# Self-attention and the last stage of a decoder merged into one program block

## The diff under test

The two blocks become one. Work of the last stage is placed in slots of the self-attention: the tables and weights in slots 0 to 6, the first group's recurrence and mixing norm in slots 10 to 19, the first part of the second group's recurrence in slots 16 to 21. Behind the slots every engine follows a written list of the same steps as before, in part in a different order. Buffers of the two parts share memory (the FFN's hidden values lie over the softmax buffers, its gated values and sums over the rotary buffers; others lie over operands of earlier stages), and so do the PSUM banks; waits in the last stage's steps hold them back until the self-attention has left a buffer or bank. To free one bank, transposed queries and keys of a tile now share a bank, and the copy of the queries waits for the spreading of the keys (kB). The weights are converted in place.

```diff
-def self_attention(nc, shared, X, aps, operands, late):
+def self_attention_and_last(nc, shared, X, aps, operands, zero, ternary, cross, out):
...
+        first = sb("first", [P, 4, 4 * D])
+        qkb, m1, m2, qk = (first[:, i, :].rearrange("p (a n) -> p a n", a=2) for i in range(4))
...
+        second = sb("second", [P, 3, 2 * SH * S])
+        diff, ex = (second[:, i, :].rearrange("p (a n) -> p a n", a=2) for i in range(2))
+        exT = second[:, 2, :].rearrange("p (a j n) -> p a j n", a=2, j=HH)
...
+        tr_p, qk_p, qT_p, z_p, v_p, o_p = (pb(n) for n in ("tr_p", "qk_p", "qT_p", "z_p", "v_p", "o_p"))
...
+        zag = first[:, 0, :].rearrange("p (a n) -> p a n", a=2)
+        fsums = first[:, 1, :].rearrange("p (t n) -> p t n", t=ST_TILES)
+        zh = second[:, :, :].rearrange("p a n -> p (a n)").rearrange("p (a f n) -> p a f n", a=2, f=ZT)
...
+        tp, gp, up, rows = [z_p, qk_p], s_p, [v_p, o_p], [tr_p, qT_p]
+        tp_of = lambda g, c: z_p if g == 0 else tp[c]
+        rows_of = lambda use: z_p if use < 2 else rows[use % 2]
...
+            def front(g, c):
+                pe.wait_ge(s["applied"], start(g) + tiles(g))
+                if g == 0 and c > 0:
+                    pe.wait_ge(e["k_ready"], 1)
+                if g == 1:
+                    if c == 0:
+                        pe.wait_ge(e["k_ready"], 2)
+                    else:
+                        pe.wait_ge(s["qkb_ready"], TILES)
+                if g > 1:
+                    pe.wait_ge(e["k_ready"], num(g - 1, c) + 1)
+                    pe.wait_ge(e["xT_ready"], num(g - 2, c) + 1)
+                for t in range(tiles(g)):
+                    ins = nc.tensor.transpose(tp_of(g, c)[:, t * P:(t + 1) * P], X[:, start(g) + t, c * P:(c + 1) * P], shared["ident"][:, :])
+                ins.then_inc(e["xt_full"], 1)
...
+            def rows_free(use):
+                if use == 0:
+                    pe.wait_ge(e["k_ready"], 3)
+                if use == 1:
+                    pe.wait_ge(e["rows_read"], 1)
+                if use == 2:
+                    pe.wait_ge(s["xT_ready"], TILES)
+                    pe.wait_ge(s["oT_ready"], TILES)
+                if use == 3:
+                    pe.wait_ge(s["qT_ready"], TILES)
+                    pe.wait_ge(s["kB_ready"], TILES)
+                if use > 3:
+                    pe.wait_ge(e["rows_read"], use - 1)
...
+                    if n < 2:
+                        if w == 0:
+                            pe.wait_ge(s["exT_ready"], TILES)
+                        elif n == 0:
+                            pe.wait_ge(s["vB_ready"], TILES)
+                            pe.wait_ge(s["sums_ready"], TILES)
+                        else:
+                            pe.wait_ge(s["on_ready"], 2 * TILES)
...
         def _(pe):
...
             for t in range(TILES + LAST_LAG):
                 if t == 1:
                     fold_bias()
+                if t == 12:
+                    front(0, 1)
+                if t == 19:
+                    front(1, 1)
+                    mixed_rows(0, 0)
                 scores(t - 3)
                 values(t - 3)
+                if t == 16:
+                    front(1, 0)
                 transpose_o(t - 5)
+                if t == 10:
+                    front(0, 0)
+                if t == 19:
+                    mixed_rows(0, 1)
                 transpose_qk(t - 2)
                 project_out(t - 5)
                 transpose_x(t)
                 transpose_ex(t - 4)
                 project_qk(t)
                 attend(t - 4)
+            transpose_mixed(0, 0)
+            transpose_mixed(0, 1)
+            gate_up(0, 0)
+            front(2, 0)
+            gate_up(0, 1)
+            gate_up(0, 2)
+            front(2, 1)
+            gate_up(0, 3)
+            mixed_rows(1, 0)
+            mixed_rows(1, 1)
+            gate_up(0, 4)
+            gate_up(0, 5)
+            down(0, 0)
+            transpose_mixed(1, 0)
+            transpose_mixed(1, 1)
+            down(0, 1)
+            gate_up(1, 0)
+            gate_up(1, 1)
+            gate_up(1, 2)
+            front(3, 0)
+            gate_up(1, 3)
+            mixed_rows(2, 0)
+            front(3, 1)
...
         def _(act):
...
-                    act.wait_ge(s["qkT_full"], n + 1)
+                    act.wait_ge(s["kB_ready"], n + 1)
...
             for t in range(TILES + LAST_LAG):
                 keep_oT(t - 5)
+                if t == 12:
+                    cuts(0, 0)
                 keep_xT(t)
+                if t == 18:
+                    keep_k(1, 0)
+                if t == 19:
+                    keep_k(1, 1)
+                exp(t - 3)
                 keep_exT(t - 4)
                 keep_qT(t - 2)
-                exp(t - 3)
+                if t == 13:
+                    exponentials(0, 0)
                 keep_v(t - 2)
+                if t == 10:
+                    keep_k(0, 0)
+                if t == 11:
+                    keep_k(0, 1)
+                if t == 14:
+                    cuts(0, 1)
+                if t == 16:
+                    exponentials(0, 1)
+            cuts(1, 0)
+            exponentials(1, 0)
+            apply_mix(0)
+            keep_x(0, 0)
+            cuts(1, 1)
+            exponentials(1, 1)
+            keep_x(0, 1)
+            nc.scalar.preload_act_table(ACT.Silu)
+            gated(0, 0)
+            gated(0, 1)
+            gated(0, 2)
+            keep_k(2, 0)
+            keep_k(2, 1)
+            gated(0, 3)
+            cuts(2, 0)
+            gated(0, 4)
+            gated(0, 5)
+            nc.scalar.preload_act_table(ACT.Exp)
+            exponentials(2, 0)
+            apply_mix(1)
+            cuts(2, 1)
+            exponentials(2, 1)
+            keep_x(1, 0)
+            nc.scalar.preload_act_table(ACT.Silu)
+            keep_x(1, 1)
+            gated(1, 0)
...
         def _(pool):
...
             for t in range(TILES + LAST_LAG):
-                late.on_pool(pool, t)
+                if t == 4:
+                    down_weights(0)
+                if t == 17:
+                    times_v(0, 1)
+                residual(t - 3)
+                if t == 6:
+                    down_weights(1)
+                turn_cos(t)
+                if t == 13:
+                    times_v(0, 0)
                 norm_scale(t - 5)
-                turn_cos(t)
-                residual(t - 3)
                 rope(t)
+                if t == 18:
+                    mix_scales(0)
+            times_v(1, 0)
+            times_v(1, 1)
+            mix_scales(1)
...
         def _(dve):
...
             for t in range(TILES + LAST_LAG):
                 if t == 2:
                     keep_bias()
-                late.on_vector(dve, t)
                 normalize(t - 5)
+                if t == 0:
+                    decay_table(0)
                 row_max(t - 3)
                 eps(t - 6)
+                if t == 15:
+                    p_scan(0, 0)
+                    weigh(0, 0)
                 subtract_max(t - 3)
+                if t == 11:
+                    log_scan(0, 0)
+                    gaps(0, 0)
+                if t == 13:
+                    log_scan(0, 1)
+                if t == 19:
+                    add_mix(0)
+                if t == 20:
+                    gaps(1, 0)
                 add_residual(t - 5)
+                if t == 17:
+                    q_scan(0, 1)
                 count(t - 5)
+                if t == 4:
+                    gate_weights(1)
+                spread_keys(t - 2)
+                if t == 18:
+                    add_own(0, 1)
+                if t == 19:
+                    log_scan(1, 1)
+                merge(t - 5)
+                if t == 19:
+                    measure_mix(0)
+                turn_sin(t - 1)
+                if t == 0:
+                    decay_table(1)
+                if t == 2:
+                    decay_table(2)
+                if t == 3:
+                    gate_weights(0)
+                if t == 18:
+                    log_scan(1, 0)
+                    back_divide(0, 1)
                 apply(t - 6)
-                spread_keys(t - 2)
-                turn_sin(t - 1)
+                if t == 14:
+                    q_scan(0, 0)
+                if t == 16:
+                    back_divide(0, 0)
                 add_bias(t)
+                if t == 13:
+                    gaps(0, 1)
+                if t == 15:
+                    add_own(0, 0)
+                if t == 16:
+                    back_quotient(0, 0)
                 invert(t - 4)
-                merge(t - 5)
+                if t == 17:
+                    p_scan(0, 1)
+                    weigh(0, 1)
+                if t == 18:
+                    back_quotient(0, 1)
+                if t == 21:
+                    gaps(1, 1)
+            q_scan(1, 0)
+            p_scan(1, 0)
+            weigh(1, 0)
+            add_own(1, 0)
```

(305 more changed lines are left out.)

620 lines of the change are left out of this document (222 added, 398 removed).

## The computation

```python
# x: [32, 64, 256]; _layernorm is (x - mean) / sqrt(var + 1e-5) over the channels
# self-attention, 16 heads of 16 channels, rotary positions, within each sequence of 64
q, k, v = rope(x @ Wq.T + bq), rope(x @ Wk.T + bk), x @ Wv.T + bv
x = _layernorm(x + softmax(q @ k.T / 4) @ v @ Wo.T + bo)
# mixing: a recurrence over the 64 positions of each sequence and channel, k = x, v = ctx
def step(carry, kv_t):
    p, q, o = carry
    no = maximum(o, u + kt); A = exp(o - no); E = exp(u + kt - no)
    y = (A * p + E * vt) / (A * q + E)
    no2 = maximum(w + o, kt); A2 = exp(w + o - no2); E2 = exp(kt - no2)
    return (A2 * p + E2 * vt, A2 * q + E2, no2), y
x = _layernorm(x + y)
# gated FFN, hidden width 704, integer weights with zero point 128
W = (wq - 128.0) * scale[:, None]
out = _layernorm(x + (silu(x @ Wg.T) * (x @ Wu.T)) @ Wd.T)
```

## Where the time went without the edit

| | before |
|---|---|
| device time, median of 3 runs | 1213.39 us (1211.51 to 1214.53) |
| device time of the profiled execution | 1218.79 us |
| span of the profiled execution | 1217.0 us |
| TensorE matmul busy | 1051.8 us (86%) |
| VectorE busy | 808.4 us (66%) |
| ScalarE busy | 657.2 us (54%) |
| GpSimd busy | 335.7 us (28%) |
| mean granted TensorE clock | 0.938 |

### Profiler output for the unedited kernel

One profiled execution on the slowest core, in us unless ns is written; L12 is line 12 of the kernel. 1 busy time (PEld: TensorE's weight loads), 2 busy tenths in 40 slices (PEclk: granted clock), 3 DMA queues, 4 the chain that ended last, 5 costly groups with the idle time before them and its releaser, 6 DMA issues. The chain is left out here.

```text
span 1217.0 us, 19925 instructions
## 1 busy us (share of the span) xinstructions
PE 1051.8 (86%) x6727; PEld 634.4 (52%) x6742; DVE 808.4 (66%) x1771; ACT 657.2 (54%) x1359; POOL 335.7 (28%) x336
## 2 busy tenths in 40 slices
PE   7999999999997999999997698987889771499986
PEld 3564574574563444444443376764566551255464
DVE  3545536526525889999997477874778847889652
ACT  3433433424654888888886266663444423455422
POOL 2422413313312000110010357673344522222110
PEclk9999999999996999999999699997999955599989
DMA  9200000000002000000000400000000001000000
GB/s 360 122 1 0 0 0 0 0 0 0 1 1 78 2 2 2 2 2 2 1 2 1 143 2 1 1 1 1 1 1 2 1 1 35 17 1 26 26 18 18
DMA packets 8613, 26.63 MB, mean 22 GB/s; under 512 B 1616, under 2 KB 2768, under 8 KB 7888
## 3 DMA queue, kind: packets, MB, share of 16 engines
q1 hardware_dynamic: 8384, 25.25, 5.5%
q10 hardware_dynamic: 144, 0.26, 0.1%
HBM read 23.41 MB, written 2.10 MB: 21 GB/s over the span
## 5 line engine op out<-in xcount | busy, mean ns | idle before, releaser
L845 DVE TENSOR_REDUCE b_nmax<-b_sp 128x2 f32<-128x512 f32 x256 | 169.2, 682 | 25.3 <-PE b_sp L683 25.2
L780 ACT ACTIVATE b_pt<-b_tp 128x512 f32<-128x512 f32 x256 | 141.5, 604 | 8.4 <-PE b_tp L705 8.2
L418 ACT COPY a_rot<-a_proj 64x512 f32<-64x512 f32 x80 | 46.6, 582 | 150.7 <-PE a_proj L315 139.3
L509 DVE TENSOR_TENSOR a_t<-a_proj,a_cosT 128x512 f32<-128x512 f32 x80 | 55.1, 688 | 104.5 <-ACT a_rot L419 104.4
L315 PE MATMUL a_proj<-a_xT,a_wq 128*128 (+1 forms) x256 | 119.6, 606 | 3.1 <-DVE a_t L509 3.1
L357 PE MATMUL a_accp<-a_wo,a_og 128*128 128x256 f32 x512 | 116.5, 382 | 0.0
L480 POOL TENSOR_TENSOR a_qr<-a_t 128x512 f32<-128x512 f32 x64 | 81.2, 1268 | 105.1 <-DVE a_t L510 105.1
L357 PEld LDWEIGHTS a_accp<-a_wo,a_og 128*128 128x128 f32 x512 | 96.2, 190 | 23.6 <-issue 11.6
L1105 POOL TENSOR_TENSOR c_h<-c_h 128x512 f32<-128x512 f32 x64 | 79.7, 1266 | 59.2 <-DVE c_h L1105 57.9
L824 POOL TENSOR_TENSOR b_lo<-b_xf,b_hi 128x256 bf16<-128x256 f32 x32 | 21.5, 672 | 220.3 <-ACT b_xf L762 220.2
L683 PE MATMUL b_sp<-b_qks 32*128 32x256 bf16 x512 | 76.4, 275 | 3.8 <-ACT b_qks L771 0.8
(11 more groups left out here) (241 smaller groups left out, 2256.4 us busy)
## 6 DMA issues: line engine op xcount, KB each, us to landing
w_fw<-in_fw SPq DMA_DIRECT2D x1, 3072.0 KB, 18.7
a_wq<-in_wqT SPq DMA_DIRECT2D x4, 512.0 KB, 8.7
a_wo<-in_woT SPq DMA_DIRECT2D x1, 2048.0 KB, 13.7
X<-in_x SPq DMA_DIRECT2D x1, 2048.0 KB, 19.4
b_cs<-in_ctx SPq DMA_DIRECT2D x1, 1920.0 KB, 7.9
e_v<-in_ctxT SPq DMA_DIRECT2D x6, 256.0 KB, 2.8
out<-X SPq DMA_DIRECT2D x3, 512.0 KB, 3.2
f_zq_in<-in_zq_in SPq DMA_DIRECT2D x1, 1408.0 KB, 7.2
```

The lines of the kernel that those rows point to most:

```text
L509: nc.vector.tensor_tensor(t1[:, m % 2, :], proj[n % 3][:, :], cosT[:, :], ALU.mult).then_inc(rope_free, 1)
L780: nc.scalar.activation(pt[:, u % 2, hh, :, :].rearrange("p k n -> p (k n)"), tp[hh % 2][:, :], ACT.Exp, scale=float(DC) ** -0.5).then_inc( ...
L845: nc.vector.tensor_reduce(nmax[:, u % 2, n, :], sp_[n % 2][:, :].rearrange("p (q n) -> p q n", q=QT), AX.X, ALU.max, negate=True).then_inc ...
```

## Forecast, written ahead of the run

VectorE was taken to bound the 186.6 us stretch: 123 us at 88% busy gives 140, plus 11 of ScalarE makes 151 instead of 187. Of 36 us saved, 3 and 4 given back leave 29: 1184 us, range 1168 to 1200.

## Timing with the edit

Run time went down by 2.6%.

The changed kernel takes 1181.88 us (median of 4 runs, 1177.26 to 1182.56) against 1213.21 us before (4 runs, 1211.51 to 1214.53): ratio 0.9739, 95% interval 0.9713 to 0.9765, so 31 us faster. The profiled execution took 1182.56 us, with a span of 1180.7 us. The profiled execution of before (1218.79 us) was some 5 us slower than that kernel's timed runs, so a difference of two traces can be a few us larger than that of the medians.

A forecast was written before the change was run, and what follows sets the result against it.

The forecast's parts named there:

- main idea: Between self-attention's last slots and first gate product, 53.6 us with TensorE little busy; its VectorE work moves into slots with room.
- the tables taken out of the late slots: Draining slots: some 8 us of VectorE work, table (5.5 us) and weights, goes to the first slots.
- The step on the length of the slots: Stretch up to the ScalarE steps before the first gate product: 123 us of VectorE work at 88% busy takes 140 us.
- The ScalarE steps behind the slots: Before the first gate product: cuts, exponentials, norm and copies on ScalarE take about 11 us.
- The two sums given back: Losses: 3 us for tables in first slots, 4 us for first FFN group's products queued behind the second group's recurrence.
- Bank and last groups: The shared bank for queries and keys and the reordered tail were taken as cancelling, with no net time.
- The rival: Self-attention slots: later query copy and inserted work stall every engine, 60 us lost against 53 saved, about 1220 us; slower 0.05.

## Afterwards

### Why the prediction was right in its time, and where its sum was wrong

The forecast was 1184 us, 29 us faster; measured were 1181.9 us and 31 us. The direction and the main idea hold: the first group's recurrence had nothing beside it, and laying it into the self-attention's slots pays. But two causes made the gain, and the forecast mis-sized parts of both, with errors that nearly cancelled.

**The main cause, the overlap, is worth 17 to 18 us.** With the first group's recurrence and mixing norm and the second group's head put back behind the slots, and all else of the change kept, the kernel took 1198.9 us against 1181.9 us; over the kernel before, each against its own set of runs, it gains 13.3 us where the changed kernel gains 31.3 us. In the traces the overlap removes 38.8 us between the slots and the first gate product (47.1 us without it, 8.3 us with it) and makes the slots 20.9 us longer (157.6 to 178.5 us; another execution with the same slots had 175.5 us). A smaller piece is worth next to nothing: with only the second group's scans and gaps taken out of the slots, the slots were 2 to 5 us shorter, the stretch behind them 6 to 7 us longer, and the kernel took 1182.9 us.

**The second cause, the tables taken out of the late slots, is worth about 10 us.** The forecast took them as 8 us of VectorE work that leaves the stretch, which at its 88% busy is 9 us, and gave 3 us back for them in the first slots: 6 us in all. Moved alone in the kernel before, they made it 9.8 us faster (1204.8 against 1214.6 us). Put back late into the one-block kernel with the first group behind its slots, they cut its gain over the kernel before from 13.3 to 3.4 us (1198.9 and 1211.2 us).

Their cost was not their length. In the kernel before, the two additions into the decay table took 5.47 us in a slot of a pipeline whose VectorE was 80% busy, beside a GpSimd step of 4.27 us with which the second one ended; they take 0.9 us in the first slot, where no GpSimd step runs. Between these two traces the slots differ by 13.3 us (170.8 and 157.5 us): 1.1 us up to the slot with the additions, 4.3 us in it, and 8.0 us after it. That the 8.0 us come from the lower clock is read from these rows; no run changes the clock alone, and none moves the GpSimd step alone. The Trainium skill, "SBUF — State Buffer", section "Who interferes with whom", says that a tensor_scalar of VectorE in a two-port mode and a GpSimd instruction exclude each other for a whole instruction. If the late addition runs in such a mode, it waits by that rule for the weight step to finish; the trace fits, with the second addition running for 4.31 us and both ending near 972 us. The last tile's norm in the changed kernel, also a tensor_scalar, looks alike: 2.39 us beside a GpSimd product of 2.16 us, where the one just before it took 0.38 us.

**The step on the length of the slots failed.** The forecast laid 123 us of VectorE work into the slots from 868 us on, took VectorE to be 88% busy there, and got 140 us, that is, slots that end at 1008 us, no later than before. Measured were 147.3 us (end at 1015.25 us). The amount of work was right, with VectorE busy for 123.9 us; the share was not, at 84%. The kernel with the first group behind the slots shows why: in the same stretch it has VectorE busy for 93.5 us of 126.4 us, so 32.9 us idle. The work laid in adds 30.4 us of busy time and makes the stretch 20.9 us longer, so idle time took up less than 10 us of it. Idle time of VectorE inside a slot could not be filled one for one. From 915 to 958 us, where the first scans and sums lie, VectorE is 92% busy, and slots of 8.7 us become 10.1, 9.0, 10.6 and 7.9 us; the next takes 14.0 us, and the granted clock from 958 to 1008 us is 0.80. How much of the 20.9 us is the clock and how much is engines waiting for each other in order was not separated.

**The ScalarE steps behind the slots**, forecast at 11 us, took 8.3 us.

**The two sums given back were not owed.** For the tables in the first slots 3 us were given; the slot starts there agree within 0.1 us. It depends on the place inside a slot: in the kernel before, with the same steps at the heads of the first slots, 3.9 us were lost there, and that kernel gained 5.4 us instead of 9.8 us. For products of the first FFN group queueing behind the second group's recurrence 4 us were given; from the first gate product to the first down product it is 26.55 us before and 26.64 us after.

**Bank and last groups were taken as cancelling.** The shared bank cost nothing in the first twelve slots. The order of the last groups is worth about 2 us in the trace and nothing that the times resolve (1180.9 against 1181.9 us with the old order back). One block, with the first group behind the slots and the tables late, still gains 3.4 us over the kernel before (1 to 6 us by its interval). That belongs neither to the overlap nor to the tables: the absent meeting of the engines, the order inside the slots and that of the last groups are left for it, and they were not taken apart further.

So the total came out in part by luck: the slots took 7.3 us more than forecast, the ScalarE steps 2.7 us less, and 7 us were given back for nothing. In the trace that puts the first gate product 2.4 us earlier than the sum has it.

**The rival**, 3 us lost in each of 20 slots and 1220 us, did not come: the loss was 18 to 21 us in all, in the slots that hold the new work, against 38.8 us taken out behind them.

### What to carry to other kernels

Work laid into the slots of a tight pipeline is not free where an engine shows idle time: of 38.8 us taken out here, 18 to 21 us came back as longer slots, and of 30 us of VectorE work less than 10 us went into idle time. Before moving large work in, look for small preparatory work that is already there: a 5.5 us step in a full slot can cost twice its length through the engine that waits behind it and the clock that falls, and the first slots may take it for nothing, if it stands at the right place in the slot. To learn what a change with several parts is worth, put one part back and also do it alone in the old kernel; for the tables both gave about 10 us here, while the forecast had 9 us less 3. Take such differences against the old kernel timed beside each: its median moved by 2.3 us between two chips.

### What the runs showed of the hardware

- The same VectorE addition on 128x520 float32 took 445 ns (0.89 us for two) with GpSimd idle, the pair 1.89 us beside a GpSimd product of 1.37 us, and 5.47 us and 5.39 us beside a GpSimd step of 4.27 us, in two kernels.
- After one idle stretch of TensorE of 4.09 us, in slots that go on with the same products, the granted clock was at its lower level for most of the following 36 us (0.55 on average). TensorE was busy for 25.2 us of these. In the other kernel with late tables the idle stretch was 3.90 us, and the granted clock behind it was 0.58 (971 to 1006 us). In the kernel before with the tables placed early it stayed at 1.00 through the same work until 988 us. The Trainium skill, "TensorE: Matmul & The Clock Gate", section "What's actually happening", says that the throttled clock is the default and that activity releases it; the trace bears on this only in part: TensorE stood idle just ahead of the fall, and the products of the draining slots, with waits between them, did not keep the clock up for most of the 36 us.
- Runs of one kernel of this family spread by up to 9 us (1204.77 to 1213.91 us in ten runs of the one-block kernel with late tables), and a single trace of the same slots by 3 us. Of the 21 runs of the kernel before that stand beside the experiments, three took 1206.58 to 1208.82 us at a mean granted clock of 0.944 to 0.950, and the others 1211.59 to 1215.83 us at 0.940 to 0.947. Differences of 2 us needed the medians, and were not resolved even by them.
